# Eight cores, a decoder of five attentions and experts: what runs between one attention and the next, and when the rotary operands are made

## The chip, the cores and the metric

The kernel runs on all eight cores of one Trainium2 chip. Each core takes 2 of the 16 sequences and shares nothing with the others. The metric is device time in microseconds (us) of the slowest core. A core has five engines with queues of their own: TensorE (PE) multiplies matrices, VectorE (DVE), ScalarE (ACT) and GpSimd (POOL) work on elements, SyncE (SP) issues DMAs. They wait for each other by semaphores.

## The reference

Batch 16, 256 rows of width 128 a sequence, and a context of 1601 rows. Five attentions or products follow one another, each added to x and normalised:

```python
x = LN(x + rope_attention(x))            # self attention, 16 heads of 8, rotary q and k, softmax
x = LN(x + wide_attention(x, ctx))       # cross attention on 1601 rows, 16 heads of 64
x = LN(x + x @ W.T + pooled(x) @ disha)  # pooled: two halves of x's columns added
x = LN(x + chunked_attention(x))         # self attention, 16 heads of 8, heads are chunks of rows
x = LN(x + cross_attention(x, ctx))      # cross attention on 1601 rows, 16 heads of 8
x = LN(x + moe(x))                       # 8 experts, top 1, 128 -> 512 -> 128, gelu
```

An attention is softmax(q k^T / sqrt(d)) v. The kernel takes the maximum of each row of scores first, in a pass of its own, and then exponentials of scores less the maximum.

## The kernel before

`decoder` (L1973) runs four blocks of attention and one of experts. A block is a program for each of the five engines with a barrier at its end, so no engine begins a block before all have ended the last. `attention8` (L756) is the block of rope, chunked and cross; `wide_attention` (L1204) that of wide, whose last units (FT, FW, FN) are the product with pooled columns.

Work is cut into **units**, written as tuples, and each engine's program is the same list of units in turn. In `attention8` the two sequences b of a core each have four groups g of four heads:

- ("A", n, i): one chunk of maxima. TensorE makes scores (L916 rope and chunked, L912 cross) into score banks 0 and 1, VectorE reduces them (L1115, L1112). Rope and chunked have four chunks a group, of 256 columns twice; cross 32 reductions, of 400 or 401 columns.
- ("MT", g): the maxima, negated and in two float16 parts (L1123, L1125), are transposed on TensorE (L925), and VectorE writes them beside the queries (L1134, four copies), so that the next product subtracts them.
- The body of a group: scores with keys on partitions (L935), exponentials on ScalarE (L1023), and the weighing with values (L948).
- The end of a group, FG: the weighed sums go through TensorE (L959), a reciprocal and a product (L1142, L1145). The end of a sequence: EO transposes (L965), EW is the output product (L972) with bias, sum and moments on VectorE (L1153), R the root on GpSimd (L1066), EN the normalisation (L1163). In the wide block: L1403, L1602 and L1604 for the sums, L1412 the output product of 32 matmuls, L1622 the normalisation.

**Operands** are made by further units. Rope: X (L598) transposes x; Q and K of a group are four matmuls (L601), two VectorE operations (L689, L691) and a few on GpSimd (L650, L653, L658, L662, the low part and the sum), V (L605, L725). The queries are then spread over partitions by four DMAs a group from SP's queue (L577). Wide: C (transposes of the context, L262), K (L271 three matmuls, L299 ScalarE, L323 VectorE), V (L280 and L303), Q (L365, L405), W (weights in two float16 parts, L309), and Z, GpSimd's clearing of the keys' pads (L388, L390, L391). `wide_attention` copies high parts of keys on ScalarE (L1498, C2). Cross: K (L454, ScalarE L471 and L472, GpSimd L479), V (L459), Q (L619, L695, L699), W (L485 to L490), whose five weights are loaded by ScalarE's queue (L434).

The **order** around the change is set by four helpers. `mixed(a, b)` merges two lists evenly, `spread` puts units between chunks of maxima, `with_maxima` puts MT so many units behind the last maximum, and `cut` parts a list into one piece for each of the eight groups. A `Beside` hands units of the next block to a block: a share (`early`) runs in its prologue, the rest in its groups, and `last` after its last group together with the last FG, EO, EW and EN. `BankPlan` gives the shared banks 5, 6 and 7 to units in turn. In the rope block all four sets of Q and K, X, V and 20% of 52 wide units stand ahead of the first maxima. The maxima of a block's first group always come after the barrier, as its first units:

```python
def mixed(a, b):

    at = [((i + (0 if us is b else 0.5)) / len(us), u) for us in (a, b) for i, u in enumerate(us)]
    return [u for _, u in sorted(at, key=lambda x: x[0])]
```

## Time and profile before

| what | us |
|---|---|
| median of 3 runs | 897.89 (896.22 to 898.01) |
| the profiled execution | 895.91 |
| its span, slowest core 5 | 894.1 |
| spans of all cores | 889.2 to 894.1 |
| mean granted clock of the cores | .930 to .938 |
| busy in the span: PE, DVE, ACT, POOL | 745.6, 650.8, 546.4, 410.3 |

The span runs from the first to the last instruction of the core; the execution's time holds 1.8 more. The rows further down are from this one execution. The granted clock is that of TensorE as a share of 2.4 GHz. In windows, rows are a stretch in us from the start of the span; the stretches are the rope loop, the gap to wide, the wide loop, the gap to chunked, the chunked loop, the gap to cross and the cross loop. A timeline row gives the start, how long its instructions took together, the engine, the line, output and inputs, how many, and in brackets the idle time before it with what ended it. A name such as DVEq means the queue of an engine, waiting between its instructions.

### The profile page before, as it was taken

How to read it: one execution, taken by the hardware profiler on the slowest of the kernel's cores; microseconds unless marked ns; L12 is line 12 of the kernel's file. 1: busy time of each engine (PE TensorE's matmuls, PEld its weight loads, DVE VectorE, ACT ScalarE, POOL GpSimd, SP SyncE). 2: the span in 40 equal slices, each digit the busy share in tenths (PEclk: the TensorE clock that was granted, in tenths of full speed). 3: DMA queues.
4: the chain of work that ended last, by engine and by line, in shares of the span. 5: the costliest groups of instructions: out<-in, count | busy, mean ns of one | idle time of the engine just before them, and what ended most of it. 6: DMA issues, size and time to landing. Idle time of an engine off the chain costs nothing. (4 is left out here: it accounts for less than half of the span.)

```text
span 894.1 us, 16134 instructions; the slowest of 8 cores (889.2 to 894.1 us)
## 1 busy us (share of the span) xinstructions
PE 745.6 (83%) x5660; PEld 359.6 (40%) x5660; DVE 650.8 (73%) x1348; ACT 546.4 (61%) x1030; POOL 410.3 (46%) x353
## 2 busy tenths in 40 slices
PE   2677875898889999999979955795899999999795
PEld 1333321344444555655535642442233333332342
DVE  2666867788887888788885847886887888981344
ACT  1244663377777788778758401491277777677594
POOL 4712430466666666566667724542012236200363
PEclk9989996899999999999999985897599999999798
DMA  6010002000000000000000001100010001100000
GB/s 176 13 40 5 30 1 72 1 1 1 1 1 1 1 1 1 1 1 1 1 1 1 15 1 36 26 2 12 1 33 28 28 28 60 37 1 1 1 1 12
DMA packets 17518, 15.14 MB, mean 17 GB/s; under 512 B 4596, under 2 KB 13558, under 8 KB 17438
## 3 DMA queue, kind: packets, MB, share of 16 engines
q1 hardware_dynamic: 14800, 11.65, 4.7%
q10 hardware_dynamic: 2638, 2.46, 1.1%
q8 instruction: 45, 0.74, 0.4%
q14 instruction: 35, 0.29, 0.1%
HBM read 12.27 MB, written 0.26 MB: 14 GB/s over the span
## 5 line engine op out<-in xcount | busy, mean ns | idle before, releaser
L1546 POOL TENSOR_TENSOR wide_acc<-wide_acc,exps 128x512 f32<-128x512 f32 (+1 forms) x164 | 209.4, 1277 | 91.8 <-ACT exps L1480 79.9
L1023 ACT ACTIVATE exps<-banks 128x512 f32<-128x512 f32 (+1 forms) x272 | 154.0, 599 | 115.7 <-PE banks L935 113.7
L1578 DVE TENSOR_REDUCE wide_mpart<-banks 128x1 f32<-128x400 f32 (+1 forms) x256 | 138.7, 572 | 48.5 <-PE banks L1356 36.6
L1480 ACT ACTIVATE exps<-banks 128x512 f32<-128x512 f32 (+1 forms) x208 | 122.2, 597 | 71.5 <-PE banks L1378 61.8
L1112 DVE TENSOR_REDUCE cross_mpart<-banks 128x1 f32<-128x400 f32 (+1 forms) x256 | 132.3, 569 | 31.3 <-PE banks L912 27.7
L1390 PE MATMUL banks<-exps,values 128*64 128x256 f32 (+1 forms) x832 | 111.3, 392 | 0.0
L1356 PE MATMUL banks<-keys,wide_Q 128*128 128x400 f16 (+1 forms) x256 | 85.6, 356 | 28.5 <-DVE wide_mpart L1578 20.8
L1377 PE MATMUL banks<-wide_Q,keys 128*128 128x256 f16 (+1 forms) x416 | 103.6, 276 | 3.5 <-ACT exps L1480 1.8
L1378 PE MATMUL banks<-wide_Q,wide_whole 128*128 128x256 f16 (+1 forms) x416 | 103.4, 276 | 0.0
L912 PE MATMUL banks<-keys,queries_apart 128*128 128x400 f16 (+1 forms) x256 | 84.6, 365 | 12.9 <-PEq L865 8.7
L935 PE MATMUL banks<-queries_apart,keys 128*128 128x512 f16 (+1 forms) x208 | 79.8, 391 | 5.8 <-DVEq L1136 2.8
L479 POOL TENSOR_TENSOR keys<-cross_raw,cross_hi 128x512 f16<-128x512 f32 (+1 forms) x32 | 30.2, 946 | 118.1 <-ACT cross_hi L472 117.7
L323 DVE TENSOR_TENSOR keys<-banks,keys 64x512 f16<-64x512 f32 (+1 forms) x128 | 73.5, 574 | 13.5 <-ACTq L300 9.9
L299 ACT ACTIVATE keys<-banks 64x512 f16<-64x512 f32 (+1 forms) x128 | 63.9, 499 | 26.5 <-PE banks L271 25.0
L1498 ACT ACTIVATE wide_whole<-keys 64x512 f16<-64x512 f16 (+1 forms) x128 | 68.7, 537 | 6.8 <-PEq L865 4.1
L948 PE MATMUL banks<-exps,values 128*32 128x256 f32 (+1 forms) x832 | 67.6, 397 | 0.0
L1390 PEld LDWEIGHTS banks<-exps,values 128*64 128x64 f32 (+1 forms) x832 | 51.4, 136 | 36.6 <-issue 19.1
L1356 PEld LDWEIGHTS banks<-keys,wide_Q 128*128 128x128 f16 x256 | 23.7, 98 | 82.6 <-DVE wide_mpart L1578 56.7
L280 PE MATMUL banks<-wide_wv_parts,contextT 128*128 128x512 f16 (+1 forms) x156 | 44.2, 395 | 10.2 <-DVEq L1148 3.3
L1377 PEld LDWEIGHTS banks<-wide_Q,keys 128*128 128x128 f16 (+1 forms) x416 | 41.4, 100 | 25.4 <-ACT exps L1480 6.9
L912 PEld LDWEIGHTS banks<-keys,queries_apart 128*128 128x128 f16 x256 | 22.9, 99 | 71.0 <-DVE cross_mpart L1112 48.8
L1378 PEld LDWEIGHTS banks<-wide_Q,wide_whole 128*128 128x128 f16 (+1 forms) x416 | 41.6, 100 | 15.7 <-issue 0.5
(231 smaller groups left out, 1164.5 us busy)
## 6 DMA issues: line engine op xcount, KB each, us to landing
moe_whole<-in_moe_w SPq DMA_DIRECT2D x16, 256.0 KB, 3.0
wide_whole<-in_ctx ACTq DMA_DIRECT2D x1, 768.0 KB
wide_whole<-in_ctx SPq DMA_DIRECT2D x1, 768.0 KB
wide_whole<-in_wide_wk ACTq DMA_DIRECT2D x1, 512.0 KB, 6.6
wide_whole<-in_wide_wv ACTq DMA_DIRECT2D x1, 512.0 KB, 8.8
queries_apart<-room SPq DMA_DIRECT2D x32, 16.0 KB, 1.8
room<-in_wide_wq SPq DMA_DIRECT2D x1, 512.0 KB, 3.6
wide_wo<-in_wide_wo SPq DMA_DIRECT2D x1, 512.0 KB, 3.4
```

The costliest lines, as they stand in the source:

```text
L323: nc.vector.tensor_tensor(K1[o, u[1] % 4, i, a:z], M(b, u)[r, 0:z - a], K1[r, u[1] % 4, i, a:z], ALU.subtract)
L912: last = nc.tensor.matmul(out[:, 0:z - a], QZ[:, par, 4 * g + j, t * 128:t * 128 + 128], KO[:, par, g, a:z], start=True, stop=True, skip_g ...
L935: nc.tensor.matmul(psB[0:kn[kt], i], KO[:, par, g, kt * 128:kt * 128 + kn[kt]], QZ[:, par, 4 * g + 2 * i:4 * g + 2 * i + 2, :], start=True ...
L1023: nc.scalar.activation(P[0:kn[kt], (g * STEPS + s) % 8].rearrange("p j q -> p (j q)"), psB[0:kn[kt], s % 2], ACT.Exp, scale=SCALE).then_in ...
L1112: nc.vector.tensor_reduce(mpart[:, t, j, part:part + 1], k.ps[:, score_banks[ch % AB], 0:cuts[part + 1] - cuts[part]], AX.X, ALU.max).then ...
L1356: nc.tensor.matmul(k.ps[:, SCORE_BANKS[ch % AB], 0:z - a], Q1[:, p % 4, i, t * 128:t * 128 + 128], K1[:, p % 4, i, a:z], start=True, stop= ...
L1377: nc.tensor.matmul(out, K1[:, p % 4, i, ks], Q1[:, p % 4, i, :], start=True, stop=False, skip_group_check=True)
L1378: last = nc.tensor.matmul(out, K2[:, p % 2, i, ks], Q2[:, p % 4, i, :], start=False, stop=True, skip_group_check=True)
L1390: last = nc.tensor.matmul(psO[i * DQ:(i + 1) * DQ, 0:S], V[0:kn[t], t, (2 * p + i) * DQ:(2 * p + i + 1) * DQ], P[0:kn[t], (p * KT + t) % 8 ...
L1480: nc.scalar.activation(P[0:kn[t], (p * KT + t) % 8].rearrange("k i q -> k (i q)"), psB[0:kn[t], (p * KT + t) % 2], ACT.Exp, scale=SCALE).t ...
L1546: nc.gpsimd.tensor_tensor(out[0:kn[t]], out[0:kn[t]], exps_of(p, t)[0:kn[t]], ALU.add).then_inc(p_summed, 1)
L1578: nc.vector.tensor_reduce(mpart[:, t, 1 - i, part:part + 1], k.ps[:, SCORE_BANKS[ch % AB], 0:cuts[part + 1] - cuts[part]], AX.X, ALU.max). ...
```

## The change

The functions for a block are parted in two: a phase object (`attention8_phase`, `wide_phase`) with a method for each unit and engine, and the loop that runs a list of units. A loop can so run units of another phase (`by("wide", -1, ...)`: name of the phase, sequence, units; -1 is work ahead of the first sequence, 2 (NB) is the tail). Each block has a `prologue`, a function `side` for each group and a `closing`.

- **Rope prologue**: X, Q and K of group 0 mixed with five context units, four maxima mixed with Q and K of group 1, three context units, MT, V. Q2, K2 and Q3, K3 go into groups 0 and 1, and the sets of sequence 1 into groups 2 to 5; X and Q0 of wide into group 7. Scores for the maxima are one group ahead and spread through the group.
- **Rope's closing**: wide's 16 first maxima, mixed with rope's tail, Q1, Q2, the copies C2, and the 13 V units of the second half of heads, then MT. The wide block begins with its scores.
- **Chunked's prologue**: the tail of wide, mixed with W of cross, the last V of chunked, its first four maxima, MT, its T units and six cross K units.
- **Chunked's closing**: cross's 32 first maxima, mixed with chunked's tail, Q1 to Q3 of cross, and twelve K units of sequence 1, then MT. X and Q0 of cross stand in the last chunked group. These twelve K units are gone from the cross loop.
- Small: output biases are loaded as one row and broadcast; buffers come from an arena (`local` in the names); x has semaphores of its own.

```diff
-        late = rope and g == 3
-        u = [] if first or late else list(ends[g])
+        u = [] if first else list(ends[g])
         u += [] if last else setups[g]
-        u += ends[g] if late and not first else []
-        if not (first and g == 0):
+        if not (first and g == 0) and not rope:
 
             u.insert(max((len(u) + 1) // 2, len(u) if last else 0), ("FG", g))
-        chunks, turn = score_chunks(b * NG + g, CA, STEP, EXTRA, NB * NG), [] if last and g == 3 else [("MT", g)]
-        if EXTRA == CA:
-
+        if chunked and not first and g == 1:
+            u += [("EW",)]
+        chunks, turn = chunks_at(b * NG + g), [] if last and g == 3 else [("MT", g)]
+        if cross:
+            u = spread(u, chunks, True)
+            u = with_maxima(u, turn, 3)
+        elif rope:
+            u = with_maxima(spread(u + side(b, g), chunks, True), turn, 2)
+            if not (first and g == 0):
+                u.insert(len(u) // 2, ("FG", g))
+            if not first and g == 1:
+                u += [("EW",)]
+            return delayed(u) if ahead else u
+        else:
             near = [a for a in chunks if a[1] == 1]
-            u = near + spread(turn + u, chunks[len(near):], True)
-        else:
-            u = spread(u, chunks, True)
-            u = with_maxima(u, turn, MT_DELAY)
-        return mixed(delayed(u) if ahead else u, besides[1 + b * NG + g])
-
-    def bank_uses(b, us):
-
-        return [(beside.phase, *u[1]) if u[0] == "beside" else (kind, b, u) for u in us
-                if u[0] not in NO_BANK and not (u[0] == "beside" and u[1][1][0] in "WZ")]
-
-    made_before = [u for s in setups for u in s if cross and u[0] in "KV"]
-    prologue = mixed([] if prologue_made else [u for s in setups for u in s if u not in made_before], besides[0])
-    post = [("FG", 0)] + [u for e in ends for u in e]
-    if beside:
-        post = mixed(post, [("beside", u) for u in beside.last])
-    plan.add(bank_uses(-1, prologue + [("MT", 3)]), banks)
+            u = near + (spread(turn + u, chunks[len(near):], True) if u else turn + chunks[len(near):])
+        return mixed(delayed(u) if ahead else u, side(b, g))
...
-                attention8(k, "rope", of("rope"), attention8_operands(k, cr, "rope", of("rope")), beside=Beside(
-                    "wide", made, operands, early=20, last=[(-1, ("X",))] + [(-1, ("Q", p)) for p in range(3)],
-        attention8(k, "chunked", of("chunked"), chunked, prologue_made=True, beside=Beside(
-            "cross", made, operands, last=[(-1, ("X",))] + [(-1, ("Q", g)) for g in range(NG)],
...
+        coming = [of_rope(-1, [("Q", 2), ("K", 2)]), of_rope(-1, [("Q", 3), ("K", 3)]), of_rope(0, [("X",), ("Q", 0), ("K", 0)]),
+                  of_rope(0, [("V",), ("Q", 1), ("K", 1)]), of_rope(0, [("Q", 2), ("K", 2)]), of_rope(0, [("Q", 3), ("K", 3)]),
+                  [], by("wide", -1, [("X",), ("Q", 0)])]
+
+        own = of_rope(-1, [("X",), ("Q", 0), ("K", 0)])
+        first = of_rope(-1, rope.first)
+        rope_made.setups = [[]] * NG
+        prologue = mixed(own, others[:5]) + mixed(first[:4], of_rope(-1, [("Q", 1), ("K", 1)])) + others[5:early] + first[4:] + of_rope(-1, [("V",)])
+        tail = by("rope", NB, rope.tail)
+        high = by("wide", -1, [("C2", i) for i in range(4)])
+        chain = [tail[0]] + by("wide", -1, [("Q", 1)]) + high[:1] + tail[1:2] + by("wide", -1, [("Q", 2)]) + high[1:2] + tail[2:4] + high[2:3] + tail[4:] + high[3:]
+        closing = mixed(by("wide", -1, wide.first[:-1]), mixed(chain, by("wide", -1, [("V", 1, t, 0) for t in range(CKT)]))) + by("wide", -1, wide.first[-1:])
...
+        fill = by("cross", -1, [("W",)]) + later[5:7] + first[:4] + keys[:1] + first[4:] + later[7:] + keys[1:5]
+        prologue = mixed(by("wide", NB, wide.tail), fill) + by("chunked", -1, [("ZQ",)]) + keys[5:6]
+        besides = cut(keys[6:] + values, NB * NG)
...
+        def beside_chunked(b, g):
+            return besides[b * NG + g] + (by("cross", -1, [("X",), ("Q", 0)]) if (b, g) == (1, 3) else [])
...
+        chain = tail[:1] + by("cross", -1, [("Q", 1)]) + tail[1:2] + by("cross", -1, [("Q", 2)]) + tail[2:4] + by("cross", -1, [("Q", 3)]) + tail[4:]
+        closing = mixed(by("cross", -1, cross.first[:-1]), mixed(chain, next_keys[:12])) + by("cross", -1, cross.first[-1:])
...
+        kept = [u for u in cross_made.setups[3] if u[0] == "K"]
+        cross_made.setups = [[("X",), ("Q", 0), ("Q", 1)], [("V", 0), ("V", 1), ("Q", 2)], [("V", 2), ("V", 3), ("Q", 3)], kept]
```

VectorE in the rope prologue, before (rotary operands L689 and L691, then the first maxima L1115; L323 is a context key):

```order
L689 SCALAR_TENSOR_TENSOR room<-banks,rope_bq,room 128x256
L691 SCALAR_TENSOR_TENSOR room<-banks,rope_bqs,room 128x256
L323 TENSOR_TENSOR keys<-banks,keys 64x512 x2
L689 SCALAR_TENSOR_TENSOR room<-banks,rope_bk,room 128x256
L691 SCALAR_TENSOR_TENSOR room<-banks,rope_bks,room 128x256
L1115 TENSOR_REDUCE rope_mfull<-banks 128x2 x4
L1123 TENSOR_SCALAR minus_max<-rope_mfull 128x8
L1125 SCALAR_TENSOR_TENSOR minus_max<-rope_mfull,minus_max 128x8
L1134 TENSOR_TENSOR queries_apart<-banks,queries_apart 32x256 x4
```

And after (L735 and L737 are L689 and L691, L902 is L1115, L910 and L912 are the maxima's two parts, L921 is L1134, L363 is L323, L771 is V):

```order
L735 SCALAR_TENSOR_TENSOR room<-banks,local,room 128x256
L737 SCALAR_TENSOR_TENSOR room<-banks,local,room 128x256
L902 TENSOR_REDUCE local<-banks 128x2 x2
L735 SCALAR_TENSOR_TENSOR room<-banks,local,room 128x256
L737 SCALAR_TENSOR_TENSOR room<-banks,local,room 128x256
L902 TENSOR_REDUCE local<-banks 128x2 x2
L910 TENSOR_SCALAR minus_max<-local 128x8
L912 SCALAR_TENSOR_TENSOR minus_max<-local,minus_max 128x8
L363 TENSOR_TENSOR keys<-banks,keys 64x512 x2
L921 TENSOR_TENSOR queries_apart<-banks,queries_apart 32x256 x4
L771 TENSOR_TENSOR room<-banks,local 128x32x8
```

The maxima of group 0 stand among the second pair of Q and K, behind one pair; V follows the copies.

VectorE at the seam from wide to chunked, before: the last normalisation (L1622), the block's end, four maxima of chunked and the copies.

```order
L1622 TENSOR_SCALAR x<-wide_y,wide_mv,wide_rstd 128x128 [waits wide_rstd_ready]
L1622 TENSOR_SCALAR x<-wide_y,wide_mv,wide_rstd 128x128
L1335 UNCONDITIONAL_BRANCH
L1102 UNCONDITIONAL_BRANCH [waits barrier_Pool_Activation_PE_DVE_SP_release]
L1115 TENSOR_REDUCE chunked_mfull<-banks 128x2 [waits chunked_scores_full] x4
L1123 TENSOR_SCALAR minus_max<-chunked_mfull 128x8
L1125 SCALAR_TENSOR_TENSOR minus_max<-chunked_mfull,minus_max 128x8
L1134 TENSOR_TENSOR queries_apart<-banks,queries_apart 32x256 [waits bank_full1]
L1134 TENSOR_TENSOR queries_apart<-banks,queries_apart 32x256 x3
```

And after (L528 to L533 are W of cross, L1476 and L1478 the reciprocal and product of wide's last group, L753 is V of chunked, L1483 the output bias):

```order
L1636 UNCONDITIONAL_BRANCH
L1252 UNCONDITIONAL_BRANCH [waits barrier_Pool_Activation_PE_DVE_SP_release]
L528 TENSOR_SCALAR local<-local 128x4 [waits cross_context_weights_loaded]
L530 CAST local<-local 128x512
L530 CAST local<-local 128x128
L533 TENSOR_TENSOR local<-local 128x512
L533 TENSOR_TENSOR local<-local 128x128
L1476 RECIPROCAL local<-banks 128x256 [waits bank_full2,wide_oT_ready]
L1478 TENSOR_TENSOR queries_apart<-local 128x256
L753 TENSOR_TENSOR room<-banks,local 128x8x64 [waits bank_full0]
L753 TENSOR_TENSOR room<-banks,local 128x8x64 [waits bank_full1]
L1483 TENSOR_TENSOR local<-banks,local 128x256 [waits bank_full2,wide_weights_loaded]
```

W of cross is the first work of the block, and wide's last sums stand behind it on the same queue.

TensorE at the seam from chunked to cross, before: L972 is the output product, L619 the cross query, L912 the maxima's scores.

```order
L972 MATMUL banks<-chunked_wo,chunked_OT 128x128 [waits bank_free2,chunked_weights_loaded]
L972 MATMUL banks<-chunked_wo,chunked_OT 128x128
L619 MATMUL banks<-cross_xT,cross_wq 128x256 [waits bank_free2,bank_free0]
L865 UNCONDITIONAL_BRANCH
L899 UNCONDITIONAL_BRANCH [waits barrier_Pool_Activation_PE_DVE_SP_release]
L912 MATMUL banks<-keys,queries_apart 128x400 [waits cross_operand_ready,cross_queries_spread0]
L912 MATMUL banks<-keys,queries_apart 128x400 x2
L912 MATMUL banks<-keys,queries_apart 128x401 [waits cross_scores_maxed]
```

And after (L665 is L619, L1150 the last two weighings, L495 is K of cross, L874 the maxima's scores, L942 is L959):

```order
L665 MATMUL banks<-local 128x256 [waits cross_operand_weights_loaded,bank_free2,bank_free0]
L1150 MATMUL banks<-exps,room 32x256 [waits chunked_exp_done]
L1150 MATMUL banks<-exps,room 32x256 x3
L495 MATMUL banks<-contextT,local 128x512 [waits bank_free1]
L495 MATMUL banks<-contextT,local 128x512 x2
L874 MATMUL banks<-keys,queries_apart 128x400 [waits chunked_scores_maxed,cross_operand_ready,cross_queries_spread0]
L874 MATMUL banks<-keys,queries_apart 128x400
L942 MATMUL banks<-identity,local 128x128 [waits bank_free2,chunked_oT_ready]
L942 MATMUL banks<-identity,local 128x128
L874 MATMUL banks<-keys,queries_apart 128x400 [waits cross_scores_maxed]
L495 MATMUL banks<-contextT,local 128x512 [waits bank_free0]
L495 MATMUL banks<-contextT,local 128x512 x2
```

The first query of cross stands ahead of the last weighing, its first maxima right behind it, and K units and chunked's tail among the maxima.

## Rows read from the trace of the kernel before

**Rows 1.** windows: length, busy us (count) per engine PE to POOL, PEclk, DMA share, GB/s

```profile
45.60:133.40 87.80, 66.12 (x412) 31.15 (x412) 62.63 (x147) 49.12 (x96) 28.01 (x31) 0.95 0.06 18
...
133.40:155.70 22.30, 11.93 (x39) 3.65 (x34) 16.98 (x50) 7.57 (x18) 0.70 (x1) 0.66 0.28 72
...
155.70:514.40 358.70, 331.99 (x2552) 183.37 (x2555) 291.85 (x528) 260.40 (x494) 236.68 (x184) 0.99 0.01 2
...
514.40:546.60 32.20, 14.63 (x198) 11.27 (x196) 18.68 (x32) 1.86 (x4) 14.85 (x8) 0.74 0.09 25
...
546.60:607.70 61.10, 52.86 (x732) 27.92 (x732) 49.28 (x118) 38.18 (x75) 25.31 (x21) 0.86 0.05 10
...
607.70:639.90 32.20, 19.73 (x56) 5.78 (x53) 24.25 (x61) 1.11 (x3) 6.79 (x3) 0.61 0.03 8
...
639.90:827.70 187.80, 178.37 (x1389) 61.62 (x1389) 140.36 (x314) 134.98 (x248) 43.83 (x49) 0.98 0.09 26
```

**Rows 2.** timeline, rope prologue: start, length, engine, line, tiles, count, [idle <-releaser]

```profile
19.62 2.05 PE L601 MATMUL banks<-room 128*128 128x256 f32 x4 [3.04 <-DMA rope_wv<-in_rope_wv]
...
25.20 18.07 SPq L577 DMA_DIRECT2D queries_apart<-room  x16
```

**Rows 3.** lines 20 to 134 us: count, busy, mean ns, idle before, releasers

```profile
L601 PE MATMUL banks<-room 128*128 128x256 f32 x64 | 18.8, 420 | 6.1 <-DMA rope_wv<-in_rope_wv 3.0 <-DVEq L324 1.3 <-DVEq L1136 1.2
...
L280 PE MATMUL banks<-wide_wv_parts,contextT 128*128 128x512 f16 x72 | 21.6, 413 | 9.0 <-DVEq L1148 3.3 <-DVEq L324 2.3 <-DVE room L691 1.8
...
L689 DVE SCALAR_TENSOR_TENSOR room<-banks,rope_bq,room 128x256 f32<-128x256 f32 x8 | 3.9, 482 | 5.8 <-PE banks L601 3.8 <-POOLq L674 1.6 <-issue 0.4
...
L1115 DVE TENSOR_REDUCE rope_mfull<-banks 128x2 f32<-128x512 f32 x32 | 21.5, 690 | 13.2 <-PE banks L916 11.5 <-issue 0.9
```

**Rows 4.** timeline, rope loop, POOL and DVE

```profile
114.36 2.77 POOL L388 MEMSET wide_whole<- 128x3202 f16 x1 [0.15 <-issue]
...
114.44 2.73 DVE L1123 TENSOR_SCALAR minus_max<-rope_mfull 128x8 f16<-128x8 f32 x1
```

**Rows 5.** timeline, wide to chunked

```profile
516.09 2.35 POOL L668 TENSOR_TENSOR room<-room 128x512 f16<-128x512 f32 x1
...
517.39 1.76 DVE L1602 RECIPROCAL wide_rsum<-banks 128x256 f32<-128x256 f32 x1 [0.84 <-PE banks L1403]
...
537.27 0.45 ACTq L434 DMA_DIRECT2D cross_bv<-in_cross_bv  x1
...
538.83 5.75 DVE L1123 TENSOR_SCALAR minus_max<-chunked_mfull 128x8 f16<-128x8 f32 x1
...
538.88 5.65 POOL L441 MEMSET values<- 128x6656 f32 x1
...
546.65 0.23 DVE L485 TENSOR_SCALAR cross_lob<-cross_bk,cross_lo 128x4 f32<-128x4 f32 x1
...
548.02 0.28 DVE L490 TENSOR_TENSOR cross_wv_parts<-cross_wv,cross_wv_parts 128x128 f16<-128x128 f32 x1
```

**Rows 6.** DMA view, 535 to 545 us: transfer, count, size, us to landing

```profile
cross_bv<-in_cross_bv ACTq DMA_DIRECT2D x1, 256.0 KB, 3.6
```

**Rows 7.** timeline, chunked to cross

```profile
608.61 0.67 PE L619 MATMUL banks<-cross_xT,cross_wq 128*128 128x256 f32 x2
...
610.71 9.84 SPq L577 DMA_DIRECT2D queries_apart<-cross_QC  x16
...
621.79 15.49 DVE L1112 TENSOR_REDUCE cross_mpart<-banks 128x1 f32<-128x400 f32 x32 [4.63 <-PE banks L912]
```

**Rows 8.** page, DMA issues: transfer, engine, count, size, us to landing

```profile
queries_apart<-room SPq DMA_DIRECT2D x32, 16.0 KB, 1.8
```

**Rows 9.** lines 546.6 to 832.7 us, columns as in Rows 3

```profile
L472 ACT ACTIVATE cross_hi<-banks,cross_lob,cross_lo 128x512 f16<-128x512 f32 x24 | 18.8, 783 | 0.0
...
L454 PE MATMUL banks<-contextT,cross_wk_parts 128*128 128x512 f16 x72 | 20.9, 401 | 0.6 <-DVE room L716 0.6
...
L479 POOL TENSOR_TENSOR keys<-cross_raw,cross_hi 128x512 f16<-128x512 f32 x24 | 27.8, 1158 | 108.8 <-ACT cross_hi L472 108.7 <-issue 0.2
```

More of the change, by code:

```diff
@@ L769, in attention8 @@
+def attention8(k, ph, guests, prologue, side, closing, sync, before_act=None, before_pool=None, also=None):
+    nc, plan, kind, made = k.nc, k.plan, ph.kind, ph.made
+    cross, rope, chunked = kind == "cross", kind == "rope", kind == "chunked"
+    KT, CA = ph.KT, ph.CA
+    NK = NKC if cross else S
     kn = [min(128, NK - 128 * i) for i in range(KT)]
@@ L1221, in wide_attention, with chunk_of, by_vector, summed @@
     back = [AB if i >= AB else CA - max(j for j in range(CA) if j % AB == i) + i for i in range(CA)]
+    M, filled, freed, begin, take, after = bank_access(k, "wide")
+    def chunk_of(ch):
+        return ch // (QT * 4), ch // 4 % QT, ch % 4
+    def by_vector(b, p, t):
+        return b == NB - 1 and p >= NP - 2 and t % 2 == 1
+    def summed(n):
+        d = sum(by_vector(m // (NP * KT), m // KT % NP, m % KT) for m in range(n))
+        return n - d, d
+    def wait_summed(eng, n):
+        eng.wait_ge(p_summed, summed(n)[0])
+        if summed(n)[1]:
+            eng.wait_ge(d_summed, summed(n)[1])
@@ new lines, in add_max, with copy_out @@
+    def add_max(dve, b, p, u):
+        take(dve, b, u)
+        for i in range(HB):
+            o = slice((1 - i) * DQ, (2 - i) * DQ)
+            nc.vector.tensor_copy(Q2[o, p % 4, i, :], M(b, u)[o, 0:S // 2].bitcast(F16))
+        dve.drain().then_inc(freed(b, u), 1)
+    def copy_out(act, b, G, p):
+        if due(G * KT):
+            act.wait_ge(pv_done, G * KT)
+        if not (b == 0 and p == 1):
+            after(act, b if p else b - 1, ("FG", (p - 1) % 8))
+        nc.scalar.activation(late.oT[:], psO[:, 0:S], ACT.Copy).then_inc(ot_ready, 1)
@@ new lines, in copy_high, with turn_out @@
+    def copy_high(act, G, p, c):
+        if due((G - 1) * KT):
+            act.wait_ge(t_full, (G - 1) * KT)
+        if G < 2 and c == 0:
+            act.wait_ge(made.k2_set, G + 1)
+        a, z = CCUTS[c], CCUTS[c + 1]
+        for i in range(HB):
+            r = slice(i * DQ, (i + 1) * DQ)
+            last = nc.scalar.activation(made.K2[r, p % 2, i, a:z], K1[r, p % 4, i, a:z], ACT.Copy)
+        last.then_inc(k2_ready, 1)
+    def turn_out(act, b, u):
+        take(act, b, u)
+        nc.scalar.activation(late.x1T[:], M(b, u)[:, 0:S], ACT.Copy).then_inc(freed(b, u), 1)
@@ new lines, in pool_unit, with load, read_out, sums_read @@
+    def pool_unit(pool, b, u):
+        if u[0] == "R":
+            root(pool, (b - 1) * 2 + u[1])
+        elif u[0] == "Z":
+            made.pool(pool, b, u)
+    def load(sp):
+        for t, src in loads:
+            sp.dma_start(t[:], src).then_inc(w_ld, 16)
+    def read_out(eng):
+        take(eng, NB, ("EW",))
+    def sums_read(eng):
+        take(eng, NB, ("FG", 0))
+    ph = Named()
+    ph.kind, ph.made, ph.before, ph.load, ph.read_out, ph.sums_read, ph.CA = "wide", made, before, load, read_out, sums_read, CA
@@ L2007, in decoder @@
-        weights = expert_weights(k, c, of("moe"))
-        attention8(k, "cross", cross, operands, prologue_made=True, also=weights)
+        wide_w, cross_w, chunked_w, rope_w = of("wide"), of("cross"), of("chunked"), of("rope")
+        c_rope_made, c_rope, c_operands, c_wide, c_chunked = (ExitStack() for _ in range(5))
+        chunked_made = attention8_operands(k, c_chunked, "chunked", chunked_w)
+        context = wide_context(k, c_operands, wide_w, ins["ctx"])
+        wide_made = wide_operands(k, c_operands, wide_w, context, chunked_made)
```

1595 lines of the change are left out of this document (847 added, 748 removed).

## The prediction

> **What bounds the kernel now.** I read the windows first, cut at the first score matmul of each stage [rows 1]. In the wide loop TensorE is busy 332.0 of 358.7 us and in the cross loop 178.4 of 187.8, at clocks .99 and .98: those 546 us are its own work, and an order of other work cannot shorten them. The three gaps between attentions, 22.3, 32.2 and 32.2 us, have TensorE busy 11.9, 14.6 and 19.7 at clocks .66, .74 and .61; VectorE is the busiest engine in each (17.0, 18.7, 24.3) and still stands a quarter of the time or more. They come to 86.7 us. Between them lie the rope loop (87.8 us, PE 66, DVE 63, neither full) and the chunked loop (61.1 us, PE 53 at clock .86). The rope prologue, up to the first scores at 45.6 us, is the last place. After 827.7 nothing is touched. So I go through seven places and sum against this execution: span 894.1, 1.8 more around it.
>
> **1. Rope prologue.** Before, four sets of Q and K, X and V and ten context units stand ahead of the first scores. The first Q matmul waits for weights at 19.62, and the first spreads go out at 25.20 [rows 2]. Now one set stands ahead, and two context units less. A group needs four spreads: 18.07/16 is 1.13 us each where data is late, but 9.84/16 = .62 where it is not [rows 2, 7], and each lands in 1.8 [rows 8]. 25.2 + 3 x .62 + 1.8 = 28.9 for the first scores. Then four reductions at .69 [rows 3] with the second Q/K pair between them, maxima at about 34.1, three context units, the transposes and four copies: first scoresT 36.9 (estimate). **-8.7.** Bounds: -6 (the mixed units each stall VectorE once) to -10.
>
> **2. Rope loop.** It takes in what left the prologue: Q2, K2, Q3, K3 of batch 0, at four matmuls of 18.8/64 = .29 us, 1.2 us each on PE [rows 3], and two operations of .48 on VectorE [rows 3], 1.05 with their gap; two context units (1.4 on DVE, 1.6 on PE). It loses the 13 V units of half 1, three matmuls of 21.6/72 = .30, .9 each, 11 us with what they wait. So DVE +5.6 and PE -3 to -5. Neither engine is full, but DVE is at 71% of this loop [rows 1] and the chain maxima, transposes, scores runs through it, with scores now one group ahead and spread out; I take +5. Further, the keys of batch 1's last set are made by POOL behind the pad memsets; one pad is 2.77 + 2 x 1.43, the pair 11.2 us, and a vector operation beside one took 2.73 [rows 4]. The queries' set had been through before. Cost 0 to 4 in the bounds. **+5**, bounds -4 (PE sets the pace) to +10 (each Q/K pair stands bare, 4 x 2.1, and some of the memset).
>
> **3. Rope to wide.** Tail, 13 V, Q1, Q2, the copies and 16 maxima, mixed. V's evictions are on ACT, its matmuls on PE; both were idle half the time here. VectorE had 17.0 us of work in 22.3 [rows 1] and now has 17.8: the Q pairs, the 16 maxima, the tail, the copies. With 13 V's between, I count one stall of .3 at each, 3.9, and .6 to the scores: 22.3. **0**, bounds -2 (no stalls) to +3 (.5 at each). The loop behind it should begin at the full clock of 2.4 GHz: its mean of .99 is .01 x 358.7 = 3.6 us of clock lost, I take two thirds of it, **-2.5**, bounds 0 to -3.
>
> **4. Wide to chunked.** This is the place where the order says something the idea does not. The tail now stands in the chunked block, and VectorE's first instruction there is W, which waits for cross_context_weights_loaded. The block starts when the last POOL product, 516.09 + 2.35, is through the barrier, about 518.9 [rows 5]. The weights are issued by ACT as the block starts: five issues, four of .45 ahead of the last, which lands after 3.6 [rows 5, 6]: 518.9 + 1.8 + 3.6 = 524.3. W takes 546.65 to 548.30, 1.65 [rows 5], so the reciprocal, which began at 517.39, begins at about 526.4. **Behind W stand** all of the tail, the V's and the maxima on VectorE, and PE and ACT wait for these. Before, 18.0 us went from the start of the reciprocal to the start of the next block (537.27 less 4 x .45 = 535.4) [rows 5]. 526.4 + 18.0 + four maxima at .69 = 547.2. Then three K's stand on PE ahead of the first scoresT, and each holds ACT for .70 + .78 = 1.48 [rows 9]; the first is under way by then: 551.0 against 546.6. What the mixing saves, the barrier's other side at 535.4 and the 5.65 memset under which a small vector operation stood 5.75 us [rows 5], is inside that: the memset now starts at the block's start and ends at about 525, when nothing but W could meet it. **+4.4**. The chunked loop then has six K's less on PE, three matmuls of 20.9/72 = .29, .87 each [rows 9], -5.2; W is gone, -1.7; X and Q0 of cross come in, +1.3; and its clock should rise: .86 over 61.1 us is up to 8.6 lost [rows 1], of which VectorE and ACT, at 81% and 62%, let little through; I take -2. **-7.6.** Together -3.2; bounds -9 (W's wait hidden, clock in full) to +4 (clock no better, K's on ACT stand bare).
>
> **5. Chunked to cross.** The first cross score waits for the spreads of Q0. Before, from Q0's first matmul to the first spread issue went 608.61 to 610.71, then 3 x .62 and 1.8: 5.7 us [rows 7, 8]. Q0 now stands one weighing (.64) before the last, so the first maxima can begin some 5.0 us after it, 612.1. Before, the tail ran in this time; now most of the tail stands behind the first maxima in turn. From there VectorE has 32 maxima, which ran at .484 alone (15.49/32) [rows 7] and whose own duration is about .57; with other work between them I take .57: 18.2. The three Q pairs, the output's bias, sum and norm come to 7.1, twelve K's on PE between give 12 stalls of .3, the last max and transposes 2.3, the copies 1.3: 612.1 + 32.5 = 644.6 against 639.9. **+4.8**, bounds +1 (the spreads covered by the tail's transposes, no stalls) to +8 (spreads late by a further 3).
>
> **6. Cross loop.** Twelve of batch 1's 16 K's leave it, nine of full width (.87) and three short (.3): 8.7 us on PE, which is 95% busy here [rows 1]. The maxima's engine has 140 us of work in 188 and does not become the bound. Its clock of .98 is 3.8 us lost at most, of which I count .3. **-9**, bounds -5 (twelve ACT pairs leave too, but the maxima now wait) to -12 (nearly the whole clock).
>
> **7. At nothing:** biases loaded as one row and broadcast, other addresses, other semaphores. The loads lie under the stages before their use; a few waits more are bounded by +-1.
>
> Sum: -8.7 + 5 + 0 - 2.5 - 3.2 + 4.8 - 9 = **-13.6**. Span 880.5, run 882.3; the median of before is 2.0 above its profiled run (897.89 against 895.91), so **884**. All bounds low would give -39, all high +15; they are independent, and I take +-10 for this case: 874 to 894.
>
> **Rivals.** *A, the gaps pay in full.* W's wait is covered, Q0's spreads too, and the rope loop absorbs its sets in idle time: 884 - 7.5 (W: 524.3 + 1.65 less 518.9, with gaps) - 4.8 - 5 = **867**. For: DVE stands a quarter of each gap. Against: W is first in VectorE's queue, and nothing can pass it. *B, slower.* With rope's scores only one group ahead, each group's maxima must be done before its transposes, and the next exponentials wait. DVE already waits 11.5 us on these score matmuls in the rope stage [rows 3]. The price is the bare chain: four maxima at .69 and the copies, some 3 to 4 us a group; over seven groups 24 instead of the 5 counted: 884 + 19 = **903**. It decides the sign once the chain is bare by 2.7 us a group (5 + 13.9 = 18.9 in seven). Against: the maxima are spread through the group and ACT has idle time. *C, it only moves work.* Every engine's sum of work is the same, and the two big loops are TensorE's own; if the loops give back what the gaps gain, since the K's that leave the cross loop appear in a longer gap (+9 there), it is **896**. *D, POOL in the way.* A tensor_scalar of VectorE on a few columns stood 5.75 us beside a memset of 5.65 and 2.73 beside one of 2.77 [rows 4, 5], while 32 reductions after 621.79 kept their pace [rows 7]. If any vector operation but a reduction is held so by POOL, the Q pairs, casts and sums of gap three, about eight, now meet twelve K products of 1.158 us [rows 9]: 8 x 1.16 = 9.3 more, **893**. The Trainium skill's page "SBUF — State Buffer", section "Who interferes with whom", says that VectorE and GpSimd share a port pair under an exclusive lock, which reductions never need; the held tensor_scalar rows agree. Against: K products wait for ACT most of the time and leave the port free.
>
> **Chances.** Forecast .60; A .15; B .12; C .08; D .05. From 874 to 894 lies the forecast; 2 in 10 may be left out, so the range runs from 866 (A inside) to 899 (C and D inside, B out, with a little at either end). The measurement can tell about 0.2%, 1.8 us: faster is the forecast, A, D and part of C, .84; same is the rest of C, .05; slower B, .11.
>
> **What would show it.** First rope scoresT at 37 (step 1). Rope loop at 93, with VectorE over 75% (2); near 112 would be B. Gap one still at 22 and the clock 1.0 from the wide loop's start (3). VectorE's first operation in the chunked block idle 5 us on a DMA, and the reciprocal 9 us later than before (4); if it isn't, A. Gap three at 37, its first maxima idle on the spreads (5); vector operations longer than before beside POOL: D. Cross groups of 22 to 23 us in place of 25 (6). Wrong most easily: step 2, where no row shows the new interlock, and the stalls at .3, an assumption in steps 3 and 5.

## The result and the profile after

The changed kernel takes 926.16 us (median of 4 runs, 925.33 to 927.07), the kernel before 897.06 in the same comparison (4 runs, 895.55 to 898.01). The ratio is 1.0334, with a 95% interval of 1.0313 to 1.0354: slower by 3.3%, where 884 was forecast, with .84 on faster and a range up to 899. The profiled execution is one of 925.33 us, its span 923.5 on core 0; the spans of the other cores are 920.1 to 923.2, at granted clocks of .929 to .936. No core stands out, so it is the program and not one core that became slower.

First the windows of the changed kernel, cut as before at the first score matmul and the last weighing of each stage. The columns are those of [rows 1]: the stretch, its length, busy us (count) of PE, PE's weight loads, DVE, ACT and POOL, the granted clock, the DMA share, GB/s.

```profile
0.20:39.10 38.90, 14.94 (x55) 9.59 (x55) 16.08 (x29) 7.97 (x12) 16.99 (x19) 0.94 0.36 103
39.10:159.40 120.30, 76.70 (x400) 36.73 (x401) 68.28 (x158) 44.78 (x87) 36.00 (x43) 0.79 0.06 15
159.40:181.70 22.30, 14.52 (x73) 6.59 (x71) 16.94 (x49) 14.33 (x29) 0.70 (x1) 0.99 0.00 0
181.70:540.10 358.40, 331.33 (x2548) 183.05 (x2548) 291.75 (x528) 260.41 (x494) 236.93 (x184) 0.99 0.02 6
540.10:574.70 34.60, 20.36 (x216) 15.85 (x215) 14.13 (x35) 6.53 (x12) 13.59 (x9) 0.75 0.09 22
574.70:639.20 64.50, 49.96 (x719) 27.04 (x718) 50.76 (x117) 34.78 (x69) 26.42 (x21) 0.89 0.04 10
639.20:674.00 34.80, 20.62 (x87) 8.89 (x85) 24.64 (x59) 14.61 (x26) 12.01 (x14) 0.83 0.03 8
674.00:856.70 182.70, 171.76 (x1353) 58.02 (x1353) 138.85 (x314) 122.91 (x224) 38.73 (x39) 0.98 0.09 26
856.70:923.50 66.80, 52.03 (x222) 22.86 (x222) 25.44 (x62) 43.45 (x78) 28.82 (x26) 0.88 0.02 5
```

Against [rows 1], with what the prediction gave each term (both in us):

```
stage                         before   after   change   forecast
rope prologue (to 45.6)         45.6    39.1     -6.5       -8.7
rope loop                       87.8   120.3    +32.5       +5.0
rope to wide                    22.3    22.3      0.0        0.0
wide loop                      358.7   358.4     -0.3       -2.5
wide to chunked                 32.2    34.6     +2.4       +4.4
chunked loop                    61.1    64.5     +3.4       -7.6
chunked to cross                32.2    34.8     +2.6       +4.8
cross loop to last weighing    187.8   182.7     -5.1       -9.0
what is left                    66.4    66.8     +0.4        0.0
sum                                             +29.4      -13.6
```

The sum is the difference of the spans, 923.5 - 894.1 = 29.4. One stage holds more than all of it: the eight others come to -3.1 together, of which the rope prologue has -6.5. The table mixes core 0 of one kernel with core 5 of the other. Core 5 of the changed kernel, cut at the same times, shows the rope loop with PE busy 76.8 of 120.3 us and a clock of .80, so the core is not what makes the difference.

**Where the rope loop's time went.** The idle time of TensorE in it rose from 21.7 us (87.8 - 66.1) to 43.6 (120.3 - 76.7), and its busy time by 10.6, though it holds 400 matmuls where it held 412. So 21.9 us are waits and 10.6 are longer busy time. The view that lists PE's waits between 39.1 and 159.4 us says which waits (line waited at, releaser: us in total, times, longest):

```profile
PE banks L1135 <- DVEq L923: 17.4, 6, 4.1
PE banks L887 <- DVE minus_max L912: 10.1, 7, 2.9
PE banks L878 <- issue: 9.4, 3, 8.4
```

And the same view of the kernel before, between 45.6 and 133.4 us:

```profile
PE banks L925 <- DVEq L324: 3.3, 1, 3.3
...
PE banks L935 <- DVEq L1136: 1.3, 1, 1.3
```

L1135 is the score matmul whose result is exponentiated, and DVEq L923 stands behind the four copies of the maxima. That wait was 1.3 us once and is now 17.4 in six, one for almost every group. L887 is the transposes of the maxima: 10.1 us in seven, released by the second part of the negated maxima, where before one wait of 3.3 stood at that place. L878 is the scores for the maxima, 9.4 us, of which one wait is 8.4. The three are 36.9 of the 43.6 us. The 1.3 of before lies just ahead of the loop's first matmul at 45.57, so within the loop the first two were 3.3 and are 27.5; the third was .6 and is 9.4. Before, the rest of the idle time was spread over many lines, the largest part of it (9.0 us in the lines view) at the V units (L280), some of which have left the loop; all waits but these three fell from 17.8 to 6.7 us.

One group in the timeline shows the chain. Copies for the second group in the changed kernel, start, length, engine, line, and in brackets the idle time:

```profile
45.57 1.29 DVE L902 TENSOR_REDUCE local<-banks 128x2 f32<-128x512 f32 x2
...
47.93 1.39 DVE L363 TENSOR_TENSOR keys<-banks,keys 64x512 f16<-64x512 f32 x2
...
47.95 0.28 PE L887 MATMUL banks<-identity,minus_max 128*128 128x128 f16 x2 [1.34 <-DVE minus_max L912]
49.51 0.48 DVE L735 SCALAR_TENSOR_TENSOR room<-banks,local,room 128x256 f32<-128x256 f32 x1 [0.19 <-issue]
...
50.52 1.19 DVE L921 TENSOR_TENSOR queries_apart<-banks,queries_apart 32x256 f16<-32x256 f16 x4
...
51.80 0.61 PE L1135 MATMUL banks<-queries_apart,room 128*128 128x512 f16 x1 [3.56 <-DVEq L923]
...
52.44 0.60 ACT L1197 ACTIVATE exps<-banks 128x512 f32<-128x512 f32 x1 [5.89 <-PE banks L1135]
```

The last reduction of the group ends at 46.86. The transposes are done at 48.23, but VectorE takes a key pair and a rotary pair first, which stand between the maxima and the copies in its queue, and copies only at 50.52. TensorE waits 3.56 us for that and ScalarE 5.89. From the last reduction to the scores it is 4.9 us, of which TensorE waits 3.56 at the scores: the first score stands ahead of everything else of the group in its queue. With nothing between, this chain is shorter. In the prologue of the kernel before, the last reduction ends at 42.80 and the first score starts at 45.57 (copies at 44.29), 2.8 us later:

```profile
40.11 2.69 DVE L1115 TENSOR_REDUCE rope_mfull<-banks 128x2 f32<-128x512 f32 x4 [0.53 <-issue]
```

In the changed kernel the seven chains are 4.9, 2.8, 2.8, 4.8, 3.4, 4.1 and 5.0 us, 27.8 together, of which seven bare ones would be 19.4. Two of them show what makes the difference. The third group's has a rotary pair in it (L735 and L737) and no key pair; the eighth group's has two pairs of context keys (L363) and no rotary one:

```profile
62.87 0.69 DVE L902 TENSOR_REDUCE local<-banks 128x2 f32<-128x512 f32 x1
...
64.04 0.48 DVE L735 SCALAR_TENSOR_TENSOR room<-banks,local,room 128x256 f32<-128x256 f32 x1
...
66.33 0.61 PE L1135 MATMUL banks<-queries_apart,room 128*128 128x512 f16 x1 [1.85 <-DVEq L923]
```

```profile
145.16 0.69 DVE L902 TENSOR_REDUCE local<-banks 128x2 f32<-128x512 f32 x1 [0.89 <-PE banks L878]
...
146.45 1.39 DVE L363 TENSOR_TENSOR keys<-banks,keys 64x512 f16<-64x512 f32 x2
...
148.03 1.39 DVE L363 TENSOR_TENSOR keys<-banks,keys 64x512 f16<-64x512 f32 x2 [0.19 <-issue]
...
150.81 0.61 PE L1135 MATMUL banks<-queries_apart,room 128*128 128x512 f16 x1 [4.05 <-DVEq L923]
```

The first takes 2.8 us (63.56 to 66.33), as long as the bare one: the rotary pair runs while the transposes are on their way. The other takes 5.0 (145.85 to 150.81). In the kernel before, the copies for the second group began at 54.95, and its first scores came at 58.37 without a wait in their row:

```profile
54.95 1.19 DVE L1134 TENSOR_TENSOR queries_apart<-banks,queries_apart 32x256 f16<-32x256 f16 x4
...
58.37 0.38 PE L935 MATMUL banks<-queries_apart,room 128*128 128x512 f16 x1
```

There the maxima were a whole group further ahead, so their copies began 3.4 us before the scores that read them. The times from copies to copies tell it for all groups. Before they are 10.7, 10.5, 12.2, 14.0, 13.3, 5.2, 8.6 (from starts at 44.29 to 118.74); after they are 12.7, 14.5, 15.5, 17.9, 15.0, 14.0, 22.1 (from 37.79 to 149.54). The differences sum to 37.2, of which the sixth and the seventh make 22.3: there the kernel before had maxima in hand and no operands to make. The changed kernel makes a set of rotary operands in each of the first six intervals and none in the seventh, the old one a set in each of the second to the fifth. So in these four, with one set in both kernels, the times grew by 12.9 us (50.0 to 62.9), and in the seventh, with none in either, by 13.5, of which the wait of the next paragraph is 8.4. From the last copies to the stage's end it was 14.7 us (118.74 to 133.4) and is 9.9 (149.54 to 159.4), which gives 4.8 back; the rest is the loop's 32.5.

**The pads.** The one wait of 8.4 us ends when the last rotary key has been made. GpSimd and TensorE between 123 and 139 us of the changed kernel:

```profile
123.43 2.77 POOL L429 MEMSET local<- 128x3202 f16 x1 [0.32 <-issue]
...
137.77 0.58 PE L878 MATMUL banks<-room,queries_apart 128*128 128x256 f16 x2 [8.44 <-issue]
...
138.82 0.60 ACT L1197 ACTIVATE exps<-banks 128x512 f32<-128x512 f32 x1 [8.86 <-PE banks L1135]
```

The clearing of the pads, six memsets, runs from 123.43 to 135.14, and the key's three products on GpSimd stand behind it (135.32 to 137.62). At 137.77 TensorE goes on, having waited 8.44 us, and ScalarE has waited 8.86. In the window from 128 to 138 TensorE is busy 1.48 us:

```profile
128.00:138.00 10.00, 1.48 (x7) 0.65 (x6) 3.59 (x10) 0.60 (x1) 9.04 (x8) 0.50 0.00 0
```

All eight cores show this wait, of 8.43 to 8.45 us. In the kernel before, the same clearing ran while every rotary key had been made (the last of GpSimd's operand work was over before it began at 108.43) and held one vector operation [rows 4], behind which the transposes waited the 3.3 us above.

**The slower work.** The granted clock over the loop is .79, where it was .95 [rows 1]. As an estimate from the two window rows, busy time multiplied by clock is 76.7 x .79 = 60.6 us of full-speed work now and 66.1 x .95 = 62.8 before: less work, done slower. At a clock of .95 the 60.6 would be 63.8 us busy, so by this estimate the clock costs 12.9 us, and the smaller work gives 2.3 of it back: 10.6. The rows of single matmuls agree, lines view of the rope loop, before and after (count, busy us, mean ns of one, idle and its releasers):

```profile
L280 PE MATMUL banks<-wide_wv_parts,contextT 128*128 128x512 f16 x63 | 19.2, 417 | 9.0 <-DVEq L1148 3.3 <-DVEq L324 2.3 <-DVE room L691 1.8
L935 PE MATMUL banks<-queries_apart,room 128*128 128x512 f16 x32 | 12.6, 394 | 1.3 <-DVEq L1136 1.3
```

```profile
L1135 PE MATMUL banks<-queries_apart,room 128*128 128x512 f16 x32 | 15.3, 478 | 17.6 <-DVEq L923 17.4
...
L320 PE MATMUL banks<-local,contextT 128*128 128x512 f16 x31 | 11.8, 500 | 1.6 <-DVE room L737 0.9 <-DVEq L364 0.7
```

A value matmul of the same form takes 500 ns for 417 (L320 is L280), the scores 478 for 394. So TensorE's time in the loop grew twice, by 21.9 us of idle time and by 10.6 of busy time at a lower clock. That the clock fell because of the waits is a reading: in the 10 us of the pads' wait it is .50, and in the 21.4 after it .79.

**The seams.** W in the chunked block is where the prediction had it:

```profile
544.53 5.65 POOL L482 MEMSET values<- 128x6656 f32 x1 [0.41 <-POOLq L1636]
...
550.34 0.43 DVE L528 TENSOR_SCALAR local<-local 128x4 f32<-128x4 f32 x1 [9.62 <-DMA local<-in_cross_bv]
...
552.32 1.76 DVE L1476 RECIPROCAL local<-banks 128x256 f32<-128x256 f32 x1 [0.19 <-issue]
```

VectorE stands idle for 9.62 us, from its last work in the wide block at 540.72 on. The first 3.8 of them belong to the change of block, which comes at 544.53; the other 5.8, until the last weights have landed, are the wait at W. So the reciprocal starts 12.2 us after the last weighing (552.32 - 540.12; L1476 is L1602), where it started 3.0 after it before (517.39 - 514.42). The first maxima are reduced by 565.85, and the first score matmul comes at 574.74, with five key units (one of them short) between 570.57 and it. And ScalarE, which still holds key pairs, gives the first exponential only at 577.83, 37.7 us after the last weighing; before it was 32.8 (547.26 - 514.42).

In the chunked loop two rows account for most of its longer start:

```profile
577.88 3.51 POOL L1028 MEMSET queries_apart<- 128x4096 f16 x1
...
579.32 2.10 DVE L910 TENSOR_SCALAR minus_max<-local 128x8 f16<-128x8 f32 x1
...
581.50 1.05 DVE L912 SCALAR_TENSOR_TENSOR minus_max<-local,minus_max 128x8 f16<-128x8 f32 x1
...
582.60 0.40 PE L887 MATMUL banks<-identity,minus_max 128*128 128x128 f16 x2 [4.12 <-DVE minus_max L912]
...
584.14 1.18 DVE L921 TENSOR_TENSOR queries_apart<-banks,queries_apart 32x256 f16<-32x256 f16 x4
```

A clearing of the queries (L1028, 3.51 us, which before ran at the block's start from 535.43 on, beside four reductions that kept their pace, 2.69 us) now falls on the maxima: an operation on 8 columns takes 2.10 us. Its partner takes 1.05 at 581.50, beside key products of GpSimd that begin at 581.35, and the transposes wait 4.12. The same pair in the kernel before:

```profile
551.53 0.18 DVE L1123 TENSOR_SCALAR minus_max<-chunked_mfull 128x8 f16<-128x8 f32 x1
551.79 0.19 DVE L1125 SCALAR_TENSOR_TENSOR minus_max<-chunked_mfull,minus_max 128x8 f16<-128x8 f32 x1
```

From the first score matmul to the second group's copies it is 9.4 us where it was 7.0. From the second group's copies on, the loop takes 55.1 us (584.14 to 639.2) where it took 54.1 (553.6 to 607.7), although six cross keys have left it.

The seam to the cross stage, of the changed kernel:

```profile
643.70 0.85 PE L874 MATMUL banks<-keys,queries_apart 128*128 128x400 f16 x2 [3.74 <-DMA queries_apart<-local]
...
650.06 0.48 DVE L745 SCALAR_TENSOR_TENSOR local<-banks,local 128x256 f16<-128x256 f32 x1
650.10 1.42 POOL L522 TENSOR_TENSOR keys<-local 128x512 f16<-128x512 f32 x2 [0.80 <-ACT local L513]
```

The first maxima wait for the spreads until 643.70, 4.5 us after the last weighing, and from there to the first score matmul it is 30.3 us. Before, the maxima began 13.6 us after the last weighing (621.26) and 18.6 followed: the gap is 2.6 longer in all. In the cross loop the first three groups, which have lost four keys each, take 24.7, 24.0 and 23.4 us (674.0 to 746.1) and the fourth 25.0; before they were 25.5, 25.6, 24.8 and 25.0.

### The profile page after: what moved, and what is told of

Its sections match the earlier page's. It is cut to its first block and busy times, and to the rows that moved or that the text cites. A ratio compares the mean times of both kernels' runs of the same rounds, so it can differ in the third digit from the quotient of the medians.

```text
span 923.5 us, 16136 instructions; the slowest of 8 cores (920.1 to 923.5 us)
## 1 busy us (share of the span) xinstructions
PE 752.2 (81%) x5660; PEld 368.6 (40%) x5660; DVE 646.9 (70%) x1348; ACT 549.8 (60%) x1030; POOL 410.2 (44%) x353
## 5 line engine op out<-in xcount | busy, mean ns | idle before, releaser
L1755 POOL TENSOR_TENSOR local<-local,exps 128x512 f32<-128x512 f32 (+1 forms) x164 | 209.6, 1278 | 91.6 <-ACT exps L1714 79.4
L1393 DVE TENSOR_REDUCE local<-banks 128x1 f32<-128x400 f32 (+1 forms) x256 | 138.8, 572 | 49.3 <-PE banks L1371 37.9
L899 DVE TENSOR_REDUCE local<-banks 128x1 f32<-128x400 f32 (+1 forms) x256 | 133.0, 569 | 31.3 <-PE banks L874 26.5
L1653 PE MATMUL banks<-local,keys 128*128 128x256 f16 (+1 forms) x416 | 103.0, 275 | 4.0 <-ACT exps L1714 1.7
L1371 PE MATMUL banks<-keys,local 128*128 128x400 f16 (+1 forms) x256 | 82.5, 343 | 25.9 <-DVE local L1393 22.0
L1654 PE MATMUL banks<-local 128*128 128x256 f16 (+1 forms) x416 | 102.8, 275 | 0.0
L874 PE MATMUL banks<-keys,queries_apart 128*128 128x400 f16 (+1 forms) x256 | 81.8, 350 | 17.9 <-DVE local L899 12.7
L1135 PE MATMUL banks<-queries_apart,keys 128*128 128x512 f16 (+1 forms) x208 | 79.6, 389 | 4.6 <-PEq L1121 1.6
L363 DVE TENSOR_TENSOR keys<-banks,keys 64x512 f16<-64x512 f32 (+1 forms) x128 | 73.4, 573 | 11.9 <-ACTq L340 8.0
L902 DVE TENSOR_REDUCE local<-banks 128x2 f32<-128x512 f32 x64 | 42.9, 690 | 49.1 <-PE banks L878 46.0
L339 ACT ACTIVATE keys<-banks 64x512 f16<-64x512 f32 (+1 forms) x128 | 63.8, 499 | 21.2 <-PE banks L311 19.7
L1428 ACT ACTIVATE local<-keys 64x512 f16<-64x512 f16 (+1 forms) x128 | 68.7, 537 | 2.8
L1150 PE MATMUL banks<-exps,values 128*32 128x256 f32 (+1 forms) x832 | 67.7, 398 | 0.0
L522 POOL TENSOR_TENSOR keys<-local 128x512 f16<-128x512 f32 (+1 forms) x32 | 30.1, 946 | 84.3 <-ACT local L513 84.0
L874 PEld LDWEIGHTS banks<-keys,queries_apart 128*128 128x128 f16 x256 | 23.5, 99 | 77.2 <-DVE local L899 55.6
L1371 PEld LDWEIGHTS banks<-keys,local 128*128 128x128 f16 x256 | 23.5, 97 | 76.8 <-DVE local L1393 53.4
L1653 PEld LDWEIGHTS banks<-local,keys 128*128 128x128 f16 (+1 forms) x416 | 41.4, 99 | 25.8 <-ACT exps L1714 6.9
```

The costliest lines, as they stand in the source:

```text
L363: nc.vector.tensor_tensor(K1[o, u[1] % 4, i, a:z], M(b, u)[r, 0:z - a], K1[r, u[1] % 4, i, a:z], ALU.subtract)
L874: last = nc.tensor.matmul(out[:, 0:z - a], QZ[:, par, 4 * g + j, t * 128:t * 128 + 128], KO[:, par, g, a:z], start=True, stop=True, skip_g ...
L899: nc.vector.tensor_reduce(mpart[:, t, j, part:part + 1], bank[:, 0:cuts[part + 1] - cuts[part]], AX.X, ALU.max).then_inc(s_free, 1)
L1135: nc.tensor.matmul(psB[0:kn[kt], i], KO[:, par, g, kt * 128:kt * 128 + kn[kt]], QZ[:, par, 4 * g + 2 * i:4 * g + 2 * i + 2, :], start=True ...
L1371: nc.tensor.matmul(k.ps[:, SCORE_BANKS[ch % AB], 0:z - a], Q1[:, p % 4, i, t * 128:t * 128 + 128], K1[:, p % 4, i, a:z], start=True, stop= ...
L1393: nc.vector.tensor_reduce(mpart[:, t, 1 - i, part:part + 1], k.ps[:, SCORE_BANKS[ch % AB], 0:cuts[part + 1] - cuts[part]], AX.X, ALU.max). ...
```

## The experiments

No experiment was run on the chip in this study: the two kernels above are all that was timed. What follows from their traces is a reading of where time stands, and no part of the change was undone or done alone. So the shares above are shown as waits and busy time, and the causes behind them are argued. Two of them stay open, and four kernels would have told them apart. Each is the changed kernel with one edit; they were not tried, and nothing is claimed of what they give.

The first would put the rope stage's order back whole (all sets ahead of the first scores, maxima two groups ahead) and keep the gaps as changed. It measures the rope stage's part against that of the other seams, but the table gives no hope that it beats the old kernel. With its order the prologue's -6.5 goes back too, and the seven other stages come to +3.4 together. The second keeps the maxima one group ahead and makes all operand sets first:

```diff
-        own = of_rope(-1, [("X",), ("Q", 0), ("K", 0)])
+        own = of_rope(-1, [u for us in rope_made.setups for u in us])
...
-        prologue = mixed(own, others[:5]) + mixed(first[:4], of_rope(-1, [("Q", 1), ("K", 1)])) + others[5:early] + first[4:] + of_rope(-1, [("V",)])
+        prologue = mixed(own, others[:early]) + first
```

If the short lead of the maxima is the cause, most of the 32.5 us stay with it; if the operand sets between the maxima are, it goes. This is the first open question, because in the trace both stand in the same queue. The rows above lean to the lead: the times grew in intervals with as many sets in both kernels, the chain with a rotary pair in it is as short as the bare one, and the longest has no rotary pair but two pairs of context keys. That points at the context keys between maxima and copies, which no run moves. The third moves the pads' clearing behind the last rotary key and asks whether its 8.4 us were on the path in full or would turn into another wait. The fourth takes the maxima into the first half of a group's units:

```diff
-            u = with_maxima(spread(u + side(b, g), chunks, True), turn, 2)
+            u = u + side(b, g)
+            half = len(u) // 2
+            u = with_maxima(spread(u[:half], chunks, True) + u[half:], turn, 2)
```

With the lead still one group, it asks whether the place of the maxima inside the group decides. The second open question is the clock: the trace shows that it is lower in the loop, but whether the 10.6 us would go with the waits is only made likely by the rows, since no run had the same order at another clock.

## Why the prediction was wrong

**Step 2, the rope loop, failed: +5 was forecast, with +10 as the upper bound, and +32.5 came.** The mechanism that came was in the text, as rival B, and the step itself wrote that the chain of maxima, transposes and scores runs through VectorE with the scores now one group ahead. Three terms of it were wrong.

The first is the lead. I costed the stage as work on two engines, neither of them full (VectorE at 71%), and added the moved work as work. What the change removed was the slack that let the two engines be out of step: in the trace of before, the scores that are exponentiated waited 1.3 us in all, and I read that as a sign of idle room and not as what a lead of two groups had bought. The chain is 2.8 us bare and 4.0 on average by the rows above (27.8 / 7), and it is paid once a group, not as a share of VectorE's idle time. Rival B had 3 to 4 us a group, seven times, 24 in all, and the two waits rose by 24.2 (from 3.3 to 27.5), 3.5 a group, above the 2.7 at which it said that the sign turns. So B had priced this part about right, and its chance of .12 was too low. Its 903 is short of 926 by 8.5 us in this loop (+32.5 for its +24) and by 15.5 in the other stages (-3.1 for -18.6), of which the chunked loop is 11. I had counted against it that the maxima are spread through the group, and this is what it speaks for: spread units end late, and other units of VectorE stand between them and the copies.

The second is the clearing of the pads. I had put 0 to 4 us on it, inside the bounds only, and the wait is 8.4 on all eight cores. The row that would have priced it was there: 11.2 us of memset in one queue, ahead of a key that another engine needs within that time. The clearing and the key's products took 14.2 us in that queue (123.43 to 137.62), and I had priced a share of it and not its length less the lead.

The third is what neither the step nor its rivals had: the clock. The loop's .95 became .79, and by the estimate above this is all of the 10.6 us of longer busy time and 2.3 more. I had given the clock to the gaps as a gain and had nowhere asked what a new wait does to the work behind it.

**The other steps.** Step 1 (-8.7) measured -6.5, inside its bounds: the first maxima's scores came at 30.02 and not 28.9, and the first scores to be exponentiated at 39.1 and not 36.9. Step 3's gap came out at its 22.3, in part by luck: VectorE was busy 16.9 us and idle 5.4 where 17.8 and 4.5 had been counted. Its gain at the start of the wide loop, -2.5, is -0.3. The premise that this loop begins at full clock failed: it begins at .50, and the last section shows what became of the gain. Step 4's gap was +4.4 and is +2.4, with the wait for the weights as told: 12.2 us to the reciprocal, 12.0 forecast. Two misses behind it partly cancel. The first maxima did not stand behind the whole tail and were reduced 25.7 us after the last weighing, where 32.8 had been counted. From there it was 8.9 us to the first score, with transposes, copies, part of the tail and five key units, where 3.8 and three had been counted. The **loop of step 4** failed too: -7.6 forecast, +3.4 measured, 11 us off; gap and loop together are +5.8, above the step's bound of +4. Its term of -5.2 for six keys took TensorE's time for what decides, and this loop waits for VectorE and GpSimd in turn. From its second to its third copies it is 18.6 us before and 18.1 after, where chunked's own operand sets stand; I read from this that the keys had filled time that was idle, which no run isolates. I had asked what the memset of 5.65 us meets, and overlooked the other, of 3.51, that the change moves into the loop. Step 5's +4.8 is +2.6: the first maxima began 4.5 us after the last weighing (4.4 forecast), and from there it was 30.3 us where 32.5 had been counted. Step 6's -9 is -5.1, within -12 to -5: four keys less gave .8, 1.6 and 1.4 us a group and not the 2.9 that I took from their matmuls alone.

**The rivals.** A, that the gaps pay in full, is out: they cost 5.0 us more together (22.3, 34.6 and 34.8 against 22.3, 32.2 and 32.2). C, that work only moves, fits the stages behind the rope loop, which sum to +3.4 (0, -.3, +2.4, +3.4, +2.6, -5.1, +.4), a small loss where it had a small gain. D, that GpSimd holds every vector operation but a reduction, is not seen in the gap that it was priced for. The query operations of the gap take .54 and .48, one of them at 650.06 beside a key product from 650.10 on and one at 655.03 beside products from 654.79 to 657.20. Before, with no key product in the gap, they took this:

```profile
609.47 0.55 DVE L695 TENSOR_SCALAR cross_hi<-banks,cross_bq,cross_lo 128x256 f16<-128x256 f32 x1 [0.19 <-PE banks L619]
...
610.11 0.48 DVE L699 SCALAR_TENSOR_TENSOR cross_QC<-banks,cross_bq,cross_hi 128x256 f16<-128x256 f32 x1
```

The Trainium skill's page "SBUF — State Buffer", section "Who interferes with whom", says that a VectorE instruction with at most one input from SBUF, outside its two-port modes, does not contend with GpSimd; the query operations read a bank of PSUM and at most one other tile element by element, and the .54 and .48 agree. Elsewhere GpSimd did hold vector operations, beside memsets (the 2.10 us beside 3.51) and beside products too. This one takes .49 alone:

```profile
591.36 2.41 POOL L718 TENSOR_TENSOR room<-room 128x512 f16<-128x512 f32 x1 [7.75 <-DVEq L768]
...
592.23 1.82 DVE L767 TENSOR_SCALAR room<-room,local 128x512 f16<-128x512 f32 x1
```

The kernel before has the same hold in its chunked loop (1.83 us at 562.28), so it is no cost of the change. B happened, and with the misses in the other stages it became 926 and not its 903.

## What to carry to other kernels

When a change shortens how far one stage runs ahead of another, price the chain from last input to first dependent result once for each turn of the loop (2.8 us bare here, up to 5.0 with other units in its queue), and not the added work by the idle share of its engines; the wait that was almost nought before is what the lead bought. Then look at which units stand inside that chain: here the chain with a rotary pair was as short as the bare one, and those with context keys were the longest. In a queue that a needed unit must pass, look for the longest operation (here a clearing) and price its length less the lead. And ask what a new wait does to the clock of the work that follows it, so that a gain booked from a faster clock in one place is set against a loss in another.

## What the runs showed of the hardware that was not expected

The granted clock was lower in the loop with more waits: .79 over 120.3 us with PE busy 64% of it, .95 over 87.8 us with it busy 75%. This is not the one long wait alone: from 39.1 to 128, ahead of it, the clock is .83. At the start of the wide loop it fell after a short pause. TensorE had a clock of 1.00 from 159.4 to 179.0, and then was busy .30 us in 2.7, waiting for the last maxima:

```profile
179.00:181.70 2.70, 0.30 (x3) 0.17 (x4) 1.47 (x6) 0.64 (x3) 0.00 (x0) 0.89 0.00 0
181.70:183.50 1.80, 1.80 (x8) 1.13 (x9) 0.37 (x1) 0.60 (x1) 0.00 (x0) 0.50 0.47 93
```

So the loop began at the lower of the two levels, 1.2 GHz, as it had in the kernel before, and was back at the upper one sooner. The first 8.3 us of that loop, after and before:

```profile
181.70:190.00 8.30, 7.02 (x38) 3.50 (x39) 5.29 (x11) 2.39 (x4) 3.79 (x3) 0.83 0.65 186
```

```profile
155.70:164.00 8.30, 7.38 (x34) 3.48 (x34) 4.53 (x9) 2.39 (x4) 3.40 (x3) 0.68 0.01 2
```

The clock is .83 for .68 there. It did give something back: the first weighing comes 5.8 us after the loop's start (187.54) where it came 6.6 after it (162.34). At the fifth weighing the lead of .8 us has shrunk to .3 (24.8 and 25.2 us after the start), and .3 is what the whole loop is shorter by. Between them, in both kernels, the clock is at .50 once more (from 201.7 to 203.7 and from 175.7 to 177.7), and the fourth weighing takes 1.98 us where it took 1.40. What took the other .5 is not settled.
